# Mean and variance of the first feed-forward's finished rows formed by ScalarE

**Profiler page.** One profiled execution on the slowest core, in us unless ns is written; L12 is line 12 of the kernel. 1 busy time (PEld: TensorE's weight loads), 2 busy tenths in 40 slices (PEclk: granted clock), 3 DMA queues, 4 the chain that ended last, 5 costly groups with the idle time before them and its releaser, 6 DMA issues. The chain is left out here.

```text
span 4187.0 us, 60080 instructions
## 1 busy us (share of the span) xinstructions
PE 3642.8 (87%) x19256; PEld 2610.9 (62%) x19256; DVE 2895.6 (69%) x5449; ACT 1885.3 (45%) x3879; POOL 1621.2 (39%) x1493
## 2 busy tenths in 40 slices
PE   4888868999499999998899769887889899999998
PEld 3555557888388788887778634444566455554666
DVE  5777656665466666645655468886889767676898
ACT  3565643443355555544343344443223366666332
POOL 3776626443466666633544311100002344441000
PEclk8999978999799999998899989998999899999999
DMA  5999902454200000001355500000200444441000
GB/s 136 302 265 264 285 28 91 148 169 145 80 16 19 19 19 18 18 2 42 100 165 163 170 27 21 21 11 17 45 0 16 98 106 109 106 109 31 11 15 15
DMA packets 228873, 358.33 MB, mean 86 GB/s; under 512 B 36482, under 2 KB 132850, under 8 KB 221810
## 3 DMA queue, kind: packets, MB, share of 16 engines
q1 hardware_dynamic: 204038, 265.38, 21.4%
q0 software_dynamic: 24544, 89.36, 8.7%
HBM read 173.82 MB, written 172.20 MB: 83 GB/s over the span
## 5 line engine op out<-in xcount | busy, mean ns | idle before, releaser
L2855 DVE TENSOR_REDUCE ab_nmx<-banks 128x1 f32<-128x512 f32 x512 | 329.7, 685 | 135.0 <-PE banks L2642 132.7
L2786 ACT ACTIVATE ab_pt<-banks 128x512 f32<-128x512 f32 x512 | 283.2, 600 | 160.4 <-PE banks L2652 152.0
L1712 POOL TENSOR_TENSOR lb_pq<-lb_pq,lb_rr 128x512 f32<-128x512 f32 x192 | 206.5, 1079 | 307.0 <-DVE lb_rr L1579 303.7
L1454 ACT ACTIVATE lb_pq<-banks,lb_nmx 128x256 f32<-128x256 f32 x384 | 178.9, 471 | 229.8 <-DVE lb_nmx L1574 226.6
L2652 PE MATMUL banks<-ab_qT,ab_kT 128*128 128x512 f32 x512 | 251.6, 496 | 5.3 <-ACT ab_pt L2786 5.3
L1574 DVE TENSOR_REDUCE lb_nmx<-banks 128x2 f32<-128x512 f32 x192 | 131.2, 683 | 156.2 <-PE banks L1306 154.9
L358 ACT ACTIVATE da_pt<-banks 128x512 f32<-128x512 f32 (+1 forms) x384 | 179.1, 536 | 125.0 <-PE banks L270 120.9
L2642 PE MATMUL banks<-ab_kT,ab_qT 128*128 128x512 f32 x512 | 209.0, 412 | 15.7 <-DVE ab_nmx L2855 11.1
L285 PE MATMUL banks<-da_pt,da_vx 128*64 128x512 f32 (+3 forms) x1024 | 166.2, 470 | 34.2 <-POOL da_pt L578 30.5
L2431 PE MATMUL banks<-w_f_dT,f_hT 128*128 128x256 f32 x768 | 181.1, 386 | 4.0 <-ACT f_hT L2467 4.0
L576 POOL TENSOR_TENSOR da_pt<-da_pt,w_da_tri 128x384 f32<-128x384 f32 x128 | 149.4, 1167 | 87.8 <-ACT da_pt L358 87.7
(11 more groups left out here) (531 smaller groups left out, 11165.0 us busy)
## 6 DMA issues: line engine op xcount, KB each, us to landing
moe_xs<-zero SPq DMA_DIRECT2D x71, 512.0 KB, 11.5
moe_ys<-zero SPq DMA_DIRECT2D x71, 512.0 KB, 10.9
moe_a_w_raw<-in_moe_w SPq DMA_DIRECT2D x48, 512.0 KB, 3.8
moe_b_w_raw<-in_moe_w SPq DMA_DIRECT2D x48, 512.0 KB, 4.0
da_spill<-da_hi SPq DMA_DIRECT2D x128, 128.0 KB, 2.4
ab_spill<-ab_hi SPq DMA_DIRECT2D x128, 128.0 KB, 2.4
ab_qT<-ab_spill POOLq DMA_DIRECT2D x32, 392.0 KB, 5.4
ab_kT<-ab_spill POOLq DMA_DIRECT2D x32, 392.0 KB, 5.4
```

What stands on the lines that cost most here:

```text
L1454: nc.scalar.activation(pq[:, n % RING, t, :], ps[:, S_BANK + n % 2, 2 * P * t:2 * P * t + 2 * P], ACT.Exp, bias=nmx[:, n % RING, t:t + 1], ...
L1712: nc.gpsimd.tensor_tensor(pq[:, n % RING, :, :], pq[:, n % RING, :, :], bcast(rr[:, n % RING, :], 2, 2 * P), ALU.mult).then_inc(s_p, 1)
L2786: nc.scalar.activation(pt[:, s % RING, :], ps[:, EXP_BANK + s % 3, :], ACT.Exp, scale=AB_D ** -0.5).then_inc(s_e, 1)
L2855: nc.vector.tensor_reduce(nmx[:, g % 2, col:col + 1], ps[:, MAX_BANK + n % 3, :], op=ALU.max, axis=AX.X, negate=True).then_inc(s_mx, 1)
```

**Starting point.**

| | before |
|---|---|
| median of 3 runs | 4198.23 us (4191.0 to 4200.62) |
| profiled execution: its time, its span | 4188.77 us, 4187.0 us |
| first feed-forward's steps, in the trace | about 2945 to 3290 us |
| 16 tiles of the loop, from the start of one pass L2255 to that of another (2985.04 to 3151.26) | 166.22 us, 10.39 a tile |
| 2990 to 3150 us, busy: PE, DVE, ACT | 140.43, 143.58, 45.28 of 160 us |
| copy of finished rows from the bank, L2471 | 373 ns each, x64 |
| granted TensorE clock, whole run; 2990 to 3150 us | 0.944; 1.00 |

**Reference program.**

```python
def _layernorm(x, axis=-1, eps=1e-05):
    m = jnp.mean(x, axis=axis, keepdims=True)
    v = jnp.var(x, axis=axis, keepdims=True)
    return (x - m) / jnp.sqrt(v + eps)
...
        def fp4_quant_dequant(x):
            """Blockwise FP4 (E2M1) quantize + dequantize along the last dim."""
            shape = x.shape
            xb = x.reshape(shape[:-1] + (shape[-1] // BLOCK, BLOCK))
            scale = jnp.max(jnp.abs(xb), axis=-1, keepdims=True) / 6.0
            scale = jnp.maximum(scale, jnp.float32(1e-12))
            xn = xb / scale
            idx = jnp.searchsorted(_MID, jnp.abs(xn))
            q = _GRID[idx] * jnp.sign(xn) * scale
            return q.reshape(shape)
```

**Patch.** The three VectorE instructions a tile go. The copy of the finished rows becomes an ACTIVATE that also gives their sum; a ScalarE step later, between the copies of the transposed product and the silu, ScalarE forms the mean and its negative from the sum, squares the rows with the negative mean as bias and sums the squares, and scales that sum to the variance. The last tile's statistics stand behind ScalarE's last step. The second feed-forward keeps the plain copy.

```diff
...
-        self.both, self.xT, self.sc, self.inv, self.v, self.m, self.sg, self.hT, self.shift = tiles
+        (self.both, self.xT, self.sc, self.inv, self.v, self.m, self.sg, self.hT, self.shift, self.square,
+         self.sums) = tiles
...
-    def act_step(self, act, t, k):
+    def statistics(self, act, t):
+        nc, total, center, squares = self.nc, self.sums[:, 0:1], self.sums[:, 1:2], self.sums[:, 2:3]
+        act.drain()
+        nc.scalar.activation(center, total, ACT.Copy, scale=-1.0 / C)
+        nc.scalar.activation(self.mv[:, t, 0:1], total, ACT.Copy, scale=1.0 / C)
+        act.drain()
+        nc.scalar.activation(self.square[:, :], self.res[:, t, :], ACT.Square, bias=center, accum_out=squares)
+        act.drain()
+        nc.scalar.activation(self.mv[:, t, 1:2], squares, ACT.Copy, scale=1.0 / C).then_inc(self.s_rows, 1)
+
+    def act_step(self, act, t, k, statistics):
...
         nc.scalar.copy(self.hT[0:64, k, 5, :], ps[0:64, 6, P:2 * P]).then_inc(self.s_hT, 1)
+        if statistics and self.there(t, -1):
+            self.statistics(act, t - 1)
         if self.there(t, 2):
             self.silu(act, t + 2, k)
         act.wait_ge(self.s_y, t + 1)
-        nc.scalar.copy(self.res[:, t, :], ps[:, 3, 0:C]).then_inc(self.s_res, 1)
+        if statistics:
+            last = nc.scalar.activation(self.res[:, t, :], ps[:, 3, 0:C], ACT.Copy, accum_out=self.sums[:, 0:1])
+        else:
+            last = nc.scalar.copy(self.res[:, t, :], ps[:, 3, 0:C])
+        last.then_inc(self.s_res, 1)
...
-    def statistics(self, dve, t):
-        core, nc = self.core, self.nc
-        dve.wait_ge(self.s_res, t + 1)
-        nc.vector.bn_stats(core.stats[:, 0, :], self.res[:, t, :])
-        dve.drain()
-        nc.vector.bn_aggr(core.mv1[:, 0, :], core.stats[:, 0, :])
-        dve.drain()
-        nc.vector.tensor_copy(self.mv[:, t, :], core.mv1[:, 0, :]).then_inc(self.s_rows, 1)
-
-    def dve_step(self, dve, t, k, statistics):
+    def dve_step(self, dve, t, k):
...
-        if statistics and self.there(t, -1):
-            self.statistics(dve, t - 1)
...
-                f1.every_tile(act, lambda t, k: f1.act_step(act, t, k), 2, 12, beside_first)
+                f1.every_tile(act, lambda t, k: f1.act_step(act, t, k, True), 2, 12, beside_first)
+                f1.statistics(act, F4_TILES - 1)
                 act.wait_ge(f1.s_rows, F4_TILES)
...
-                f1.every_tile(dve, lambda t, k: f1.dve_step(dve, t, k, True), 2, 12, beside_first)
-                f1.statistics(dve, F4_TILES - 1)
+                f1.every_tile(dve, lambda t, k: f1.dve_step(dve, t, k), 2, 12, beside_first)
```

More of the change, by code:

```diff
@@ L2367, in tiles @@
                 sb("inv", [P, F4_W // F4_BLK]), sb("v", [P, 1, F4_W]), sb("m", [P, 1, F4_W]), sb("sg", [P, 2, F4_I]),
-                sb("hT", [P, 2, F4_IC, P]), sb("shift", [P, F4_TILES, 1]))
+                sb("hT", [P, 2, F4_IC, P]), sb("shift", [P, F4_TILES, 1]), sb("square", [P, C]), sb("sums", [P, 3]))
     def every_tile(self, eng, step, head, tail, beside):
@@ L3102, in _ @@
                 f2.silu(act, 1, 1)
-                f2.every_tile(act, lambda t, k: f2.act_step(act, t, k), 10, 4, beside_last)
+                f2.every_tile(act, lambda t, k: f2.act_step(act, t, k, False), 10, 4, beside_last)
             @block.vector
@@ L3124, in _ @@
                 f1.product(dve, 0, 0)
-                f1.every_tile(dve, lambda t, k: f1.dve_step(dve, t, k, True), 2, 12, beside_first)
-                f1.statistics(dve, F4_TILES - 1)
+                f1.every_tile(dve, lambda t, k: f1.dve_step(dve, t, k), 2, 12, beside_first)
                 att.dve_scales(dve, AB_EARLY, B, 2)
                 att.dve(dve, -38, NS + 3)
-                f2.every_tile(dve, lambda t, k: f2.dve_step(dve, t, k, False), 10, 4, beside_last)
+                f2.every_tile(dve, lambda t, k: f2.dve_step(dve, t, k), 10, 4, beside_last)
             @block.gpsimd
```

**After the run.** New time over old: 0.9964, so close to no change.

| | before | after |
|---|---|---|
| median of 7 runs each | 4197.82 us (4188.16 to 4200.62) | 4179.23 us (4175.32 to 4187.17) |
| ratio to before | | 0.9964, 95% interval 0.9955 to 0.9973 |
| profiled execution: time, span | 4188.77, 4187.0 us | 4187.17, 4185.4 us |
| a tile of the loop (bank copy of tile 3 to that of tile 19, by 16) | 10.41 us | 9.71 us |
| tiles 0 to 3, bank copy to bank copy | 28.94 us | 28.95 us |

The kernel became 0.36% faster (0.27 to 0.45%): by the ratio some 15 us (the two medians lie 18.6 us apart), where 8 were forecast. The two spans differ by only 1.6 us, and that isn't the gain: the profiled execution of the changed kernel reaches tile 0's bank copy at 2977.45 us and that of the kernel before at 2962.69, 14.76 us apart, in stages ahead of the changed statistics.

The account below looks back on a forecast made before the run. VectorE only just sets the loop's pace, and TensorE can use only its wait: -5.5 us over 18 tiles, -6 and +1 behind the loop, +0.5 at the first tiles, +2 at the end; about -8, 4190 us, 4183 to 4200 in 8 of 10.

Parts of the forecast that it names:

- Which engine bounds, and that TensorE's room is the limit of the gain: In the loop VectorE only just sets the pace; of about 1.1 us taken off it, TensorE can use only its wait.
- The room on TensorE's side: In the loop, TensorE's wait for the rounded rows: 0.42 us in one tile, 0.74 in the next, mean 0.58.
- The price of the slower bank copy: In the loop, the copy with a sum puts 0.3 us on TensorE's path, leaving about 0.3 us a tile.
- Behind the loop: After the loop, about half of TensorE's 10.7 us of waits for VectorE goes, -6 us, less 1 us for the slower copy.
- The first tiles: At the start, the first tiles, bound by TensorE, lose 0.5 us.
- The end: At the last tile, statistics take longer on ScalarE and the square root's table loads behind them: +2 us.
- The way to the slower side: In the loop, Square and Silu share no table, two 1.28 us loads a tile: about 4210 us; held unlikely, slower 0.12.

**Why the prediction had the direction and half the size.**

The kernel became 0.36% faster (interval 0.27 to 0.45%), about 15 us by the ratio; 8 us were forecast, 4190 us with a range of 4183 to 4200, and the median came to 4179.23. The direction was forecast, the size was not.

**The main cause.** Before, VectorE set the pace of the feed-forward's loop at 10.41 us a tile, its passes back to back, and TensorE waited for its rounded rows. Without the three small VectorE instructions (with them, 1.27 and 1.09 us from the product's end to the next first pass, in turn) TensorE sets the pace: 9.71 us a tile. It is TensorE's own path, with the bank copy that it waits for in it, since 0.42 us of VectorE's work with its drain (bn_stats) put back left 9.71, a second squaring pass on ScalarE left 9.71, and only what lies on the path from the last down matmul to TensorE's next one moved it: with the plain bank copy back it was 9.60. The slower copy put alone into the kernel before left 10.41, since there TensorE waited for VectorE anyway.

**Which engine bounds, and that TensorE's room is the limit of the gain: right.** The prediction said that of the 1.1 us taken from VectorE only TensorE's wait can be had. 0.70 us a tile were had.

**The room on TensorE's side was taken too small: the step that failed.** The prediction read it from the idle column (the bracket behind a row) at the transposes, 0.42 us in one tile and 0.74 in the next, mean 0.58. With the plain copy and without VectorE's statistics the tile took 9.60 us, so the room was 10.41 - 9.60 = 0.81 us. The missing part lies in starts, not in the idle column. Before, the transposes started 1.11 and 1.44 us after the residual's matmul, and without any wait they start 0.53 us after it, so VectorE held them for 0.58 and 0.91 us, mean 0.75. The rows of the kernel before, of two tiles of the loop and of tile 1, where nothing is waited for between the two (the transposes of the first pair start at 3045.46 us, after 0.42 us of idle time):

```profile
2972.63 0.69 PE L2416 MATMUL banks<-residual,ident 128*128 x2 [0.55 <-ACT residual L2471]
2973.16 0.38 PE L2394 MATMUL banks<-ident,f_both 128*128 128x128 f32 x2
...
3044.35 0.69 PE L2416 MATMUL banks<-residual,ident 128*128 x2 [0.64 <-ACT residual L2471]
...
3054.59 0.69 PE L2416 MATMUL banks<-residual,ident 128*128 x2 [0.64 <-ACT residual L2471]
...
3056.03 0.43 PE L2394 MATMUL banks<-ident,f_both 128*128 128x128 f32 x2 [0.74 <-DVE f_both L2271]
```

The idle column said less, since it counts from the modelled end of the residual's matmul, recorded with 0.69 us, though the next one can start 0.53 us behind its start. The other 0.06 us: gate and up start 0.87 us behind the transposes in place of 0.93. The Trainium skill, "Perfetto Trace Analysis", section "Per-instruction lifecycle: what the profiler-reported window actually captures", says that TensorE's end times are estimated from the instruction's size and an SBUF delay; a record of 0.69 us whose successor starts after 0.53 fits that, though a true overlap of the two would look the same.

**The price of the slower bank copy was taken too high.** It was forecast at 0.3 us a tile, from an Exp pass of an earlier stage at 0.47 us plus 0.20 us for reading the sum. It was 0.11 us (9.71 against 9.60). A copying ACTIVATE takes 0.383 us against 0.373 for the plain copy, the Exp pass was no measure for it, and the read of the sum starts 0.28 us behind the ACTIVATE's start and so overlaps it: 0.28 + 0.19 = 0.47 us to the end of both, 0.10 more than 0.37. The earlier stage's timeline already shows such an overlap: the read starts 0.37 us behind the start of an ACTIVATE of 0.47.

Both errors have the same sign, 0.23 us of room and 0.19 us of price: 0.3 us a tile was forecast, 0.70 measured. Over the 16 periods between tiles 3 and 19 that is 11.2 us in place of some 5.

**Behind the loop** a net 5 us were forecast and 7.4 measured (130.48 to 123.08 us). The prediction let half of TensorE's 10.7 us of waits for VectorE go; in the same window they fell to 4.4. It took 1 us off for the slower copy. That is too much by an estimate from the traces: with the plain copy back, and less the 4.01 us that its tile 22 took more, this part is 122.94 us against 123.08. No run takes the rest of the 7.4 us apart: the first ten of these tiles, at a granted clock of 1.00 in both traces, gave 5.9 us, and the last two 1.5, in which the mean granted clock was 0.66 and 0.69 before and 0.78 and 0.74 after, so that some of it may be the clock's. And it rests on luck that nothing of it was lost: GpSimd's addition of 1024 columns meets VectorE's last rounding pass there. In the changed kernel VectorE starts 0.34 us earlier and is undisturbed, as in the kernel before (0.33 us). In the kernel with bn_stats back GpSimd was first, the pass took 3.15 us in place of 1.16, TensorE waited 2.17 us and then ran at a mean granted clock of 0.60, and the tile took 4.0 us more. With the plain copy back the same happened.

**The first tiles** were forecast to lose 0.5 us and lost none (28.94 and 28.95 us): the slower copy added 0.1 us to each of the first two, and what VectorE no longer does gave it back in the third.

**The end** was forecast at +2 us and measured at +1.4: 3.10 us from the last bank copy to the square root, against 1.68. How much of it reaches the end of the kernel isn't shown.

**The way to the slower side didn't come about.** Square and Silu were feared to need different tables. The changed kernel has the same five table loads at the silu as the kernel before and none at the square. The Trainium skill, "ScalarE: Activation LUTs", section "Table sets: the hidden batching unit", says that cheap functions stand in every set as filler; that Square next to Silu needs no load is what this trace shows.

**The sum with measured terms**: -11.2 in the loop, -7.4 behind it, 0 at the start, +1.4 at the end, -17.2 us. The ratio's interval is 11 to 19 us. The sum comes from one trace of each kernel.

**What to carry to other kernels.**

Where two engines are close to each other, work that leaves the one that sets the pace is worth the other's room, and this room is read from start to start: the distance between two TensorE starts in a waiting tile less the distance between the same two in a tile where nothing is waited for between them (here the first tiles, 0.54 and 0.53 us). The two tiles must be alike in what goes before: behind the loop, where the residual's matmul follows other work without a wait, the distance is 0.43 us, and with it the room would come out 0.1 us too large. The idle column gave 0.58 us for 0.75. A sum formed beside a copy costs what its read sticks out past the copy, here 0.1 us, and even that only where the copy releases the engine that sets the pace; on an engine that idles, 1.5 us of small passes a tile were free.

**What the runs showed of the hardware that was not expected.**

A shift of VectorE's last rounding pass against GpSimd's addition by less than a microsecond changed one tile by 4 us. It is the order of the two starts that goes with it: GpSimd first, 3.15 us for VectorE's pass (two kernels); VectorE first, 1.16 (four kernels, among them the kernel before and the changed one, each time by 0.33 or 0.34 us). The wait that followed on TensorE (2.17 and 2.44 us in the two kernels that had it) was itself followed by granted clocks of 0.60 and 0.69 over some 4 us, so that about as much again was lost as had been waited. A wait can do this without GpSimd's addition: in the kernel before with only the sum put beside the copy, TensorE waited 1.96 us for VectorE in a later tile and the clock was 0.62 over the next 4 us, while after 1.77 us in the same tile of the kernel before it stayed at 1.00. So a clock that falls ahead of the last two tiles, in which it falls in every kernel, came with three of the four experiments and neither with the kernel before nor with the changed one. It makes a kernel's time a poor measure of changes this small. The plain copy, 0.11 us a tile better in the loop and so 1.8 us in all, did not show in the time, whose interval was some 14 us wide.
